# Wavelet reconstruction kernel: products of two units grouped by their width, 32 of 64 tiles whole instead of 40

## The edit

The units 0 to 5 of batches 0 to 2 are issued in pairs (n, n + 1). Within a pair, ranges 0 and 1 of unit n are in halves, each followed by a channel range of unit n + 2; then come ranges 2 to 4 of unit n and 0 and 1 of unit n + 1, whole, as one block of 32 tiles; then the other channel ranges of unit n + 2, and ranges 2 to 4 of unit n + 1 in halves with the channel ranges of unit n + 3 between and behind them. Before, each unit had a block of 20 whole tiles, 40 in a pair. Units 6 and 7, and all of the last batch, keep their order and their widths. The other engines' programs are the same.

```diff
@@ -64,7 +64,6 @@
 STATS = [(0, 1), (2, 3), (4,), (5,), (6,), (7,), (), ()]
 RS = 4
 ALL = B * UNITS
-BEHIND = ((), (), (), (0,), (1, 2, 3, 4))
 BANKS_C, BANKS_HW = 3, 4
 assert TILES == sum(WIDTHS) and max(WIDTHS) * OWN + N1 - OWN <= 512 and SHORT == [4, 9] and PT == 22 * P
 
@@ -375,7 +374,9 @@
 
             def in_halves(b, n, j):
 
-                return b + 1 == B or n + 1 == STRIPS or (b, n) == (0, 0) or j >= 3
+                if b + 1 == B or n + 1 == STRIPS or (b, n) == (0, 0):
+                    return True
+                return j >= 3 if n + 2 == STRIPS else (j < 2) == (n % 2 == 0)
 
             def rows_columns(b, n, j):
 
@@ -416,15 +417,36 @@
                         channels(0, k, j)
                 if j:
                     rows_columns(0, 0, j - 1)
+            def two_units(b, n):
+
+                for j in range(2):
+                    if (b, n) != (0, 0):
+                        rows_columns(b, n, j)
+                    channels(b, n + 2, j)
+                if (b, n) != (0, 0):
+                    for j in range(2, RANGES):
+                        rows_columns(b, n, j)
+                if n + 1 == SHIFT_AT and b + 1 < B:
+                    shift_sums(b + 1)
+                for j in range(2):
+                    rows_columns(b, n + 1, j)
+                for j in range(2, RANGES):
+                    channels(b, n + 2, j)
+                for j in range(2, RANGES):
+                    rows_columns(b, n + 1, j)
+                    channels(b, n + 3, j - 2)
+                for j in range(3, RANGES):
+                    channels(b, n + 3, j)
+
             for b in range(B):
-                for n in range(STRIPS):
-                    if n == SHIFT_AT and b + 1 < B:
-                        shift_sums(b + 1)
+                if b + 1 < B:
+                    for n in range(0, STRIPS - 2, 2):
+                        two_units(b, n)
+                for n in range(0 if b + 1 == B else STRIPS - 2, STRIPS):
                     if n == SUMS_UNIT and b + 1 < B:
                         moment_sums(b + 1)
                     for j in range(RANGES):
-                        if (b, n) != (0, 0):
-                            rows_columns(b, n, j)
+                        rows_columns(b, n, j)
                         if n + 1 == STRIPS and b + 1 < B:
 
                             if j == 0:
@@ -433,9 +455,8 @@
                                 for k in range(2):
                                     channels(b + 1, k, r)
                         if n + 2 < STRIPS:
-
-                            for r in (j,) if b + 1 == B else BEHIND[j]:
-                                channels(b, n + 2, r)
+                            channels(b, n + 2, j)
+
         @block.scalar
         def _(act):
             act.wait_ge(gmask_loaded, 16)
```

## The computation

```python
def _gn(v, G=32, eps=1e-5):
    B_, H_, W_, C_ = v.shape
    g = v.reshape(B_, H_, W_, G, C_ // G)
    m = jnp.mean(g, axis=(1, 2, 4), keepdims=True)
    s = jnp.var(g, axis=(1, 2, 4), keepdims=True)
    return ((g - m) / jnp.sqrt(s + eps)).reshape(v.shape)

def _L0_conv_ref(x, h):
    h0 = h[::-1]
    sign = jnp.where(jnp.arange(h.shape[0]) % 2 == 0, -1.0, 1.0).astype(h.dtype)
    h1 = sign * h
    out = x
    for axis in range(1, x.ndim):
        s, w = jnp.split(out, 2, axis=axis)
        out = _recon_axis(s, w, h0, h1, axis)   # each half upsampled by 2, correlated with its 8 taps, summed
    return out

return x + _L0_conv_ref(_gn(x), L0_conv_h)
```

## The kernel as it stood

| | us |
|---|---|
| median of 3 runs | 430.13 (424.01 to 439.57) |
| profiled execution: its time, and its span | 427.32, 425.8 |
| spans of the eight cores | 414.4 to 425.8, granted clock 0.984 to 1.000 |
| TensorE busy with products | 362.2 (85%) |
| VectorE busy | 244.2 (57%) |
| ScalarE busy | 195.9 (46%) |
| one of ScalarE's two copies per channel range, mean | 0.506 |
| DMA, mean rate | 283 GB/s, 120.71 MB |

### Profiler output for the unedited kernel

How to read it: one execution, slowest core, us unless ns; L and a number is a source line. 1 busy time by engine, 2 the same in 40 slices (tenths; PEclk the granted TensorE clock), 3 DMA queues, 4 the chain that set the end, 5 groups by cost and what they waited for, 6 DMA issues and landing times.

```text
span 425.8 us, 14930 instructions; the slowest of 8 cores (414.4 to 425.8 us)
## 1 busy us (share of the span) xinstructions
PE 362.2 (85%) x6200; PEld 349.4 (82%) x6200; DVE 244.2 (57%) x531; ACT 195.9 (46%) x376; POOL 20.3 (5%) x42
## 2 busy tenths in 40 slices
PE   0000978799999999989998989989999997999996
PEld 0000878799999989989998989989999988999996
DVE  2699646995557518595557518696556421333333
ACT  0010054344444595434445495424447694455461
POOL 0000300000000000000000000000000000000000
PEclk9999999699999999999998999999999998999999
DMA  7999999929999989999999999999998573566625
GB/s 204 319 335 336 317 337 326 339 73 331 295 355 349 334 317 239 341 282 353 307 325 323 323 346 259 335 287 346 320 351 322 165 249 102 209 236 232 222 102 199
DMA packets 17058, 120.71 MB, mean 283 GB/s; under 512 B 2400, under 2 KB 2912, under 8 KB 5344
## 3 DMA queue, kind: packets, MB, share of 16 engines
q1 hardware_dynamic: 12528, 87.25, 65.6%
q0 software_dynamic: 4464, 32.51, 19.0%
HBM read 86.20 MB, written 33.55 MB: 281 GB/s over the span
## 4 chain that ended last, share of the span: by engine, by line
PE 57%; DMA 21%; SPq 8%; DVE 7%; issue 5%; ACT 1%; POOL 1%; DVEq 0%; ACTq 0%; POOLq 0%
PE ps_hw L394 36%; PE ps_c L371 20%; DMA x_ring<-x 17%; DMA masks_sb<-masks 4%; SPq L269 3%; DVE records L504 3%; SPq L271 3%; DVE resid L633 2%; ACT z L457 1%; SPq L262 1%; PE ps_stat L335 0%; SPq L277 0%; DVE sums L539 0%; PE ps_stat L350 0%; POOL taps_sb L309 0%
## 5 line engine op out<-in xcount | busy, mean ns | idle before, releaser
L394 PE MATMUL ps_hw<-m_hw,z 128*64 128x112 f32 (+1 forms) x3296 | 236.3, 267 | 7.5 <-issue 2.9
L394 PEld LDWEIGHTS ps_hw<-m_hw,z 128*64 128x64 f32 (+1 forms) x3296 | 219.8, 152 | 13.3 <-issue 9.3
L457 ACT ACTIVATE z<-ps_c 64x448 f32<-64x448 f32 (+1 forms) x310 | 156.8, 506 | 160.5 <-PE ps_c L371 156.6
L633 DVE TENSOR_TENSOR resid<-ps_hw,resid 128x496 f32<-128x496 f32 (+2 forms) x160 | 99.0, 619 | 123.9 <-PE ps_hw L394 122.0
L371 PE MATMUL ps_c<-mc_full,x_ring 115*64 115x96 f32 x2816 | 139.2, 248 | 7.2 <-issue 3.5
L371 PEld LDWEIGHTS ps_c<-mc_full,x_ring 115*64 115x64 f32 x2816 | 126.5, 137 | 12.3 <-issue 11.7
L504 DVE BATCH_NORM_STATS2 records<-x_ring 128x6 f32<-128x512 f32 (+1 forms) x192 | 114.0, 637 | 37.4 <-DMA x_ring<-x 37.2
L327 POOL DMA_DIRECT2D out<-resid x31 | 16.7, 538 | 348.7 <-DVE resid L637 348.7
L335 PE MATMUL ps_stat<-shares,ones 128*128 128x18 f32 (+1 forms) x16 | 3.3, 289 | 33.5 <-DVE shares L544 33.5
L335 PEld LDWEIGHTS ps_stat<-shares,ones 128*128 128x128 f32 x16 | 2.6, 203 | 34.4 <-issue 33.9
L402 PE MATMUL ps_hw<-ones 128*128 128x128 f32 x64 | 9.6, 321 | 10.4 <-DVE records L504 10.4
(11 more groups left out here) (28 smaller groups left out, 24.6 us busy)
## 6 DMA issues: line engine op xcount, KB each, us to landing
x_ring<-x SPq DMA_DIRECT2D x24, 1408.0 KB, 16.6
resid<-resid_in SPq DMA_DIRECT2D x32, 1024.0 KB, 15.5
out<-resid POOLq DMA_DIRECT2D x31, 1024.0 KB, 12.1
x_extra<-extra SPq DMA_DIRECT2D x4, 1504.0 KB, 22.2
x_ring<-x SPq DMA_DIRECT2D x8, 640.0 KB, 20.7
x_ring<-x SPq DMA_DIRECT2D x6, 768.0 KB, 20.0
x_ring<-x SPq DMA_DIRECT2D x2, 512.0 KB, 21.3
out<-resid SPq DMA_DIRECT2D x1, 608.0 KB, 3.4
```

The source lines that it names most:

```text
L394: mm = nc.tensor.matmul(ps_hw[g % BANKS_HW][at:at + step, i * OWN:i * OWN + N1], z[:, FIRST[j] + i, at:at + step], m_hw[:, (n + 1) % 2, :] ...
L457: ins = nc.scalar.activation(to[:, :, q, :], src[q * 64:q * 64 + 64, 0:n * CO].rearrange("p (n c) -> p n c", c=CO), ACT.Copy)
L633: ins = nc.vector.tensor_tensor(r, src[:, 0:size], r, ALU.add)
```

## Forecast, written ahead of the run

TensorE was taken to bound the kernel from about 60 us; 0.7 to 1.0 us per pair gave 6 to 9 us over nine pairs, about half surviving, so 430.1 less about 4 gave 426 us, range 418 to 434.

## On the chip

New time over old: 1.0148, so slower.

The changed kernel took 431.75 us, median of 4 runs (427.50 to 433.04), against 427.48 us for the kernel before (median of 4, 424.01 to 439.57). The ratio is 1.0148 with a 95% interval of 1.0103 to 1.0192: slower by about 1.5%, where 426 us was forecast.

A forecast was written before the change was run, and what follows sets the result against it.

The forecast's parts named there:

- From 60 us on TensorE bounds the kernel: Around two middle units TensorE is busy 22.66 of 23.00 us at granted clock 1.00, so it sets the pace.
- The array's own saving: In batches 0 to 2 TensorE's time shrinks 0.7 to 1.0 us per pair, 6 to 9 us over nine pairs.
- the run of four channel ranges: At a unit's end: without this run and with one width switch per pair, 0.4 to 0.7 us is saved.
- About half survives, the rest is lost to the statistics and the ring: Each batch's closing statistics rest on ring loads, which bunch and delay the records; about 4 us of gain stays.
- 436 us by VectorE behind and PSUM banks full: Late ring release holds VectorE, four PSUM banks fill, TensorE stands 2 to 4 us per batch beyond savings; slower 0.08.

## Review

### Why the prediction was wrong

**The main cause of the slower time: TensorE's instructions come late.** They arrive in blocks of about 123 products with their weight loads, over the same DMA engines that carry the data, and between 80 and 345 us these are nearly full (share 0.90 to 0.94 on each core, about 300 GB/s). The changed kernel puts more products with 64 weight columns in a row and so gets through a block sooner; what it saves on the array it spends waiting for the next block. Idle time for which the profile names no releaser rose from 5.3 us to 15.1 us, the mean of the cores between 80 and 345 us, and on the slowest core it was 22.8 us. Of the 100 gaps behind these 15.1 us, 91 (14.4 us per core) ended 1.0 to 1.8 us after a packet of TensorE's instructions had landed. Over the whole span, and with three quarters of the residual loads and stores left out in both kernels, the mean of the eight cores adds up like this (us, profiled executions):

| | before | changed | before, less traffic | changed, less traffic |
|---|---|---|---|---|
| span | 420.0 | 422.8 | 413.4 | 403.9 |
| TensorE busy | 357.2 | 353.8 | 354.8 | 347.6 |
| idle, no releaser | 9.0 | 18.6 | 7.0 | 4.6 |
| idle, waiting for another engine or a transfer | 48.8 | 46.0 | 46.9 | 47.1 |
| idle in gaps under 0.15 us | 5.1 | 4.4 | 4.8 | 4.5 |

With full traffic the idle time without a releaser rose by 9.6 us and ate up all that the other rows gave. With less traffic the changed order is the faster one: 409.91 us against 418.66, 8.75 us less, where with full traffic it is 1.5% slower. Of the 18.9 us that the lighter load gave the changed kernel, 14.0 are idle time without a releaser; of the 6.6 us that it gave the kernel before, 2.0. At four instructions the gaps shrank from 1.4 to 3.0 us down to 0.3 to 0.7; at a fifth, where the DMA share was 0.94 for the moment, 2.97 became 2.49.

The Trainium skill, "Runtime: NRT & Kernel Launch", section "Instruction fetch mechanics", says that an engine's instructions are refilled in blocks of 16 KiB, 256 instructions, by a DMA queue of the sequencer while the current block executes. By that rule the trace agrees: a block of 123 products is 246 records with the weight loads, which leaves room for the waits between them, and the page of the profile shows 0.84 MB in 51 instruction packets. The section also calls the crossing mostly hidden; here a single gap at one cost up to 3.7 us.

**"From 60 us on TensorE bounds the kernel": the step that failed.** TensorE was busy 22.66 of 23.00 us, and I took that to mean that a faster array shortens the path, less a loss to late data. But the array can be no faster than its instructions come, and the sum had no term for that. The kernel before stood near this edge: its 352 records per pair in about 22.1 us are 7.7 us per block. In the changed kernel the next packet landed 6.1 us after a block had begun (median after the 91 gaps) and TensorE went on 1.4 us later, so a block had to last about 7.5 us, by this estimate, and three blocks with 5.7, 8.2 and 5.6 us of work lasted 8.7, 8.9 and 8.5 us. Idle time without a releaser was in the trace of the kernel before, on all eight cores (6.4 to 12.2 us over the span, the mean 9.0), and I put it at nothing.

**The array's own saving was nearly right.** I forecast 0.7 to 1.0 us per pair and 6 to 9 us in all. With less traffic TensorE was busy 7.2 us less in the changed order than in the order before; the 8.75 us between these two kernels hold 2.4 us (mean of the cores) of less idle time without a releaser besides. Per pair the saving was a little under the forecast: with full traffic and without the gap in it, a pair lasted 21.5 us (156.78 to 179.34, less 1.10) against 22.1 for two units of the kernel before (159.72 to 181.78), 0.6 less. A whole tile costs 0.229 us in the changed kernel (32 in 7.32 us, from 161.25 to 168.57), where I had read 0.235. The other term, 0.4 to 0.7 us for the run of four channel ranges, was put too high: the run of three that is left still takes 2.28 us for 48 records (168.57 to 170.85), where the rate of the last batch gives 1.99.

**"About half survives, the rest is lost to the statistics and the ring" was wrong in kind.** VectorE did wait longer for ring loads, as I had argued: 31.1 us against 23.3 before, the mean of the cores. But this did not reach TensorE, whose idle time behind another engine or a transfer fell from 48.8 to 46.0 us. In the chain that ended last the share of DMA fell from 21% to 4%. So the loss is not one of late data.

**"436 us by VectorE behind and PSUM banks full" named the right direction by the wrong road.** Between 80 and 345 us TensorE waited for no addition on the slowest core, against 2.3 us in six waits before. That the 431.75 us lie within the stated 418 to 434 is luck as well: the range was built on another loss.

**After a stall the clock is often lower too.** On the slowest core the gap of 2.97 us ended at 268.15, and the granted clock was 0.50, the lower of its two levels (1.2 GHz), until about 274 us. A run of 46 records of whole tiles took 8.14 us, where 23 tiles at 0.229 us are 5.3, so that gap cost about 2.9 us more than itself. In the changed kernel's windows from 263.79 us (PE busy, clock, DMA share, GB/s):

```profile
263.79:268.15 4.36, 1.39 (x14) 0.90 0.93 298
268.15:270.00 1.85, 1.85 (x9) 0.50 0.99 314
270.00:272.00 2.00, 2.00 (x11) 0.50 1.06 313
272.00:274.00 2.00, 2.00 (x11) 0.50 0.96 250
274.00:276.29 2.29, 2.29 (x21) 0.98 0.97 235
```

It is not one case. Between 80 and 345 us the eight cores of the changed kernel had 20 gaps of 1.9 us or more, and at the end of 16 of them the clock fell; it did not after the one of 2.96 us that ended at 183.57. The time at the lower clock rose from 1.8 to 8.5 us per core, which costs about 3.3 us of array work, an estimate from half the difference. This is most of why busy time fell by 3.4 us with full traffic and by 7.2 with less.

**Which part of the change does it.** Here the gaps are again the idle time without a releaser between 80 and 345 us. With the pairs kept and every tile whole, they fell to 2.9 us, so it is not the pairing as such; the time was 431.47 us, as whole tiles cost the array more (TensorE busy 367.9 us on the mean of the cores, against 353.8 in the changed kernel). With the pairs kept and 39 of 64 tiles whole, nearly the instruction count of before, the gaps were 15.6 us and the kernel 1.25% slower than before: grouping does it with nearly the same tiles. With the order of before and 34 of 64 whole, no grouping, they were 13.2 us and the kernel 1.5% slower: fewer whole tiles alone does it too. What both share, by this account, is more blocks that the array finishes before the next is there; how many there are was not counted. The shares of the two within the changed kernel were not separated. That a block comes late under load is time that passes before its packet starts: after a gap the next packet began 4.9 us (median) behind the start of the block with full traffic and 2.2 us with less, and took 0.97 us in both. What it waits for there is not seen in these traces. The lower traffic also changed more than the instruction supply: it made the order before faster by 10.8 us (418.66 against 429.5), while its gaps between 80 and 345 us fell only by 1.9 us.

### What to carry to other kernels

Where a busy engine shows idle time for which the profile names no releaser, count the instructions between the gaps: a constant spacing, and gaps inside a run that has no wait, point at the instruction supply. Where the trace has the packets of the instruction queue, see whether the gaps end just after one has landed. With nearly full DMA engines a block of instructions that is through early gains little: here the next one could start some 7.5 us after it (an estimate, median), and in the late cases 8.5 to 9.2 us after it. Replacing one slower instruction by two faster ones can then lose although the array gains. The order that is best under full DMA may not be the best once bytes are taken off it.

### What the runs showed of the hardware

- A tile as one matmul with 128 weight columns took 0.229 us in the changed kernel, 19% more than as two with 64 in the kernel before (0.193 us), with half the instructions.
- After an idle gap TensorE went on 1.4 us (median) after the packet with its next block of instructions had landed, in the kernel before, the changed kernel and both with less traffic alike (1.36 to 1.42 us).
- Blocks of instructions that ended in a gap took 8.5 to 9.2 us from start to start with the DMA share near 1.00; at a share of 0.63 thirteen blocks, in two stretches, passed with 1.4 us idle in all.
- In the changed kernel 16 of the 20 gaps of 1.9 us or more between 80 and 345 us were followed at once by the lower clock (0.50); four were not, among them one of 2.96 us.
- Twelve waits on a semaphore long since set cost TensorE up to 0.41 us ahead of a range of products, an estimate that puts all of the 37.2 us on the 90 ranges (about 3 us of it are gaps of the instruction supply), so instructions that give the array no work are not free.
